# A mixed pipeline of convolution and feed-forward on one core: one level of Strassen's algorithm, operands streamed per 512-token block

## What was changed

The up product and the down product, the routed ones included, are each split in 2 x 2 quarters and computed with seven quarter products in place of eight (Strassen's algorithm in Winograd's form), for 8 blocks of 512 tokens. A unit is a pair of 128-column chunks of the intermediate size with their far halves; there are 10 per block. The seven products of a unit accumulate in three banks, and a bank is read (ACT `copy_first` and `first_quarter`, DVE `take`) before the next product adds to it. The results are relu'd, squared, summed to seven operands (`hop_sums`) and split (`hop_high`, `hop_low`). The seven weight operands of each unit are made once: those of up during the first four pairs' convolution, those of down during the first block's up units (`prep_diffs`, `prep_high`, `prep_low`). They are stored in DRAM, and loaded again for every block through a ring of four groups of five. Only four pairs are convolved before the first block; the other 28, four per block, are issued between the half products of down of the block before. The hidden values no longer go through DRAM. The rows' LayerNorm runs from SBUF during the up units of the next block.

The diff, cut to its core; a line of "..." marks what is left out:

```diff
+PRODUCTS = 7
+A_OP = (1, 4, 3, 2, 5, 6, 0)
+BANK = (0, 1, 2, 0, 1, 2, 1)
+UNITS = 10
+ROUTED = (2, 3)
+GROUPS = 28
...
+            def load_weights(B, gi):
+                n = GROUPS * B + gi
+                if n >= 4:
+                    m, B0 = (gi - 4) % GROUPS, B if gi >= 4 else B - 1
+                    if m < 14:
+                        sp.wait_ge(u_prod, 70 * B0 + 5 * m + 5)
+                    else:
+                        sp.wait_ge(d_half, 28 * B0 + 4 * ((m - 14) // 2) + 3 + m % 2)
+                if gi < 14:
+                    at = 5 * gi
+                else:
+                    at = 70 + 5 * (gi - 14)
+                s = group_slot(n)
+                sp.dma_start(ring[:, s:s + 5, :], wst.ap()[:, at:at + 5, :]).then_inc(w_in[n % 4], 16)
...
+            def hop_low(B, u):
+                q = UNITS * B + u
+                pool.wait_ge(hop_hi, 2 * q + 1)
+                pool.tensor_tensor(hops[:, u, 0:3, 1, :], Hq[:, u % 2, 1:4, :], hops[:, u, 0:3, 0, :],
+                                   ALU.subtract).then_inc(hop_loA, 1)
...
+            def prep_high(p):
+                b11, b12, b21, b22 = prep_blocks(p)
+                stage, scale = prep_stage(p), prep_scale(p)
+                if p >= UNITS:
+                    act.wait_ge(raw_in[p % 2], 16 * ((p - UNITS) // 2 + 1))
+                stage_free(act, p)
+                act.activation(shaped(stage[:, 0, 0, :], b11), b11, ACT.Copy, scale=scale)
+                act.activation(shaped(stage[:, 3, 0, :], b21), b21, ACT.Copy, scale=scale)
+                act.activation(shaped(stage[:, 5, 0, :], b22), b22, ACT.Copy, scale=scale).then_inc(prep_hi, 1)
+                act.wait_ge(prep_diff, p + 1)
+                act.activation(stage[:, 1, 0, :], prep_z[:, 3, :], ACT.Copy, scale=scale)
+                act.activation(stage[:, 2:7:2, 0, :], prep_z[:, 0:3, :], ACT.Copy, scale=scale).then_inc(prep_hi, 1)
...
+            def copy_first(B, u):
+                q, s = UNITS * B + u, u % 2
+                act.wait_ge(u_prod, 70 * B + 7 * u + 1)
+                if q >= 2:
+                    act.wait_ge(h_sums, 2 * (q - 1))
+                if u == 0:
+                    act.wait_ge(op_loS, 4 * B + 4)
+                act.activation(Hq[:, s, 0, :], bank[3 * s][:, 0:2 * P], ACT.Copy).then_inc(u_act, 1)
+            def first_quarter(B, u):
+                q, s = UNITS * B + u, u % 2
+                act.wait_ge(u_prod, 70 * B + 7 * u + 4)
+                if u == 0:
+                    act.wait_ge(op_loY, 2 * B + 2)
+                if q >= 2:
+                    act.wait_ge(hop_loA, q - 1)
+                if is_routed(u):
+                    act.activation(Hq[:, s, 2, :], bank[3 * s][:, 0:2 * P], ACT.Copy).then_inc(u_act, 1)
+                else:
+                    act.activation(Hq[:, s, 2, :], bank[3 * s][:, 0:2 * P], ACT.Relu, scale=s_c).then_inc(u_act, 1)
+            def three_quarters(B, u):
+                q, s = UNITS * B + u, u % 2
+                if is_routed(u):
+                    return
+                act.wait_ge(u_ev, 5 * q + 4)
+                link(act.activation(Hq[:, s, 1:4:2, :], Hq[:, s, 1:4:2, :], ACT.Relu, scale=s_c))
+                act.wait_ge(u_act, 2 * q + 2)
+                act.activation(Hq[:, s, 1:4, :], Hq[:, s, 1:4, :], ACT.Square).then_inc(h_ready, 1)
+            def last_quarter(B, u):
+                q, s = UNITS * B + u, u % 2
+                if is_routed(u):
+                    return
+                act.wait_ge(u_ev, 5 * q + 5)
+                link(act.activation(Hq[:, s, 0, :], Hq[:, s, 0, :], ACT.Relu, scale=s_c))
+                act.activation(Hq[:, s, 0, :], Hq[:, s, 0, :], ACT.Square).then_inc(h_ready, 1)
+            def hop_high(B, u, part):
+                q, s = UNITS * B + u, u % 2
+                if part == 0:
+                    if B == 0 and u == 8:
+                        act.wait_ge(down_stored[1], 16 * 4)
+                    if is_routed(u):
+                        act.wait_ge(r_mul, 4 * B + 2 * (u - ROUTED[0]) + 1)
+                    else:
+                        act.wait_ge(h_ready, h_count(B, u) + 1)
+                    act.activation(hops[:, u, 0:3, 0, :], Hq[:, s, 1:4, :], ACT.Copy).then_inc(hop_hi, 1)
+                else:
+                    act.wait_ge(h_sums, 2 * q + 2)
+                    act.activation(hops[:, u, 3:7, 0, :], Hq[:, s, 4:8, :], ACT.Copy).then_inc(hop_hi, 1)
...
+            def unit(B, u):
+                q, s = UNITS * B + u, u % 2
+                for i in range(PRODUCTS):
+                    gi, k5 = divmod(7 * u + i, 5)
+                    if k5 == 0:
+                        weights(B, gi)
+                    slot = group_slot(GROUPS * B + gi) + k5
+                    if u == 0:
+                        if i in (0, 3):
+                            pe.wait_ge(op_loX, 2 * B + 2)
+                        elif i in (1, 2):
+                            pe.wait_ge(op_loS, 4 * B + 3)
+                        elif i in (4, 5):
+                            pe.wait_ge(op_loS, 4 * B + 4)
+                        else:
+                            pe.wait_ge(op_loY, 2 * B + 2)
+                    if i == 0 and u >= 2:
+                        pe.wait_ge(u_act, 2 * (q - 2) + 2)
+                    elif i == 0 and B:
+                        pe.wait_ge(d_act, 4 * (B - 1) + 3 + s)
+                    elif i == 0 and u == 0:
+                        pe.wait_ge(masked, 8)
+                        pe.wait_ge(u_ready, 8)
+                    elif i == 1 and u >= 2:
+                        pe.wait_ge(u_ev, 5 * (q - 2) + 5)
+                    elif i == 1 and B:
+                        pe.wait_ge(d_ev, 10 * (B - 1) + 9 + s)
+                    elif i == 3:
+                        pe.wait_ge(u_act, 2 * q + 1)
+                    elif i >= 4:
+                        pe.wait_ge(u_ev, 5 * q + i - 3)
+                    wt = ring[:, slot, :].rearrange("p (a k m) -> p a k m", a=2, k=4)
+                    o = bank[3 * s + BANK[i]][:, 0:2 * P]
+                    for k in range(4):
+                        for n, (a, m) in enumerate(((0, 0), (0, 1), (1, 0))):
+                            ins = pe.matmul(o, wt[:, a, k, :], ops[:, A_OP[i], m, k, :], start=(i < 3 and k == n == 0),
+                                            stop=(k == 3 and n == 2), skip_group_check=True)
+                    ins.then_inc(u_prod, 1)
+            def half_product(B, h):
+                i, g, part = h // 4, h // 2 % 2, h % 2
+                gi = 14 + 2 * i + part
+                if g == 0:
+                    weights(B, gi)
+                if part == 0:
+                    if i == 0:
+                        pe.wait_ge(u_act, 2 * (UNITS * B + 8 + g) + 2)
+                    elif i == 1:
+                        pe.wait_ge(u_ev, 5 * (UNITS * B + 8 + g) + 5)
+                    elif i == 3:
+                        pe.wait_ge(d_act, 4 * B + g + 1)
+                    elif i >= 4:
+                        pe.wait_ge(d_ev, 10 * B + 2 * (i - 4) + g + 1)
+                o = bank[3 * g + BANK[i]][:, :]
+                for k5 in range(5):
+                    u = 5 * part + k5
+                    if i == 0 and g == 0:
+                        pe.wait_ge(hop_loA, UNITS * B + u + 1)
+                    if i == 1 and g == 0:
+                        pe.wait_ge(hop_loB, UNITS * B + u + 1)
+                    wt = ring[:, group_slot(GROUPS * B + gi) + k5, :].rearrange("p (a m) -> p a m", a=2)
+                    for n, (a, m) in enumerate(((0, 0), (0, 1), (1, 0))):
+                        ins = pe.matmul(o, hops[:, u, A_OP[i], a, g * P:g * P + P], wt[:, m, :],
+                                        start=(i < 3 and u == n == 0), stop=(u == UNITS - 1 and n == 2),
+                                        skip_group_check=True)
+                ins.then_inc(d_half, 1)
...
+            B_ = 64
+            turn(0, 0)
+            turn(0, 1)
+            for t in range(4):
+                convolve(t, 0)
+                convolve(t, 1)
+                if t < 3:
+                    turn(t + 1, 0)
+                    turn(t + 1, 1)
+                energy(t)
+            for B in range(BLOCKS):
+                for u in range(UNITS):
+                    unit(B, u)
+                    if u == 0:
+                        gate_logits(B)
+                    if u == 1:
+                        route_rows(B)
+                for h in range(GROUPS):
+                    half_product(B, h)
+                    if B + 1 < BLOCKS and h < 24:
+                        m, r = divmod(h, 6)
+                        t = 4 * B + 4 + m
+                        if r < 2:
+                            turn(t, r)
+                        elif r < 4:
+                            convolve(t, r - 2)
+                        elif r == 5:
+                            energy(t)
...
+            def prep_diffs(p):
+                b11, b12, b21, b22 = prep_blocks(p)
```

(257 more changed lines are left out.)

1304 lines of the change are left out of this document (638 added, 666 removed).

## What the kernel has to compute

```python
mask = (arange(L) < length[:, None])
u_m = u * mask[:, None, :]
y = irfft(rfft(u_m, n=2*L) * rfft(kernel, n=2*L), n=2*L)[..., :L]   # causal convolution, one kernel per channel
hidden = (y + u_m * D[:, None]) * mask[:, None, :]

logits = hidden @ gate_w                        # 1024 -> 8
routing_weights, _ = top_k(logits, 2)
h = relu(hidden @ up_w) ** 2                    # 1024 -> 2048
shared = h @ down_w                             # 2048 -> 1024
latent = (hidden @ fc1_w) @ expert_w            # 1024 -> 512 -> 512
routed = (latent * sum(routing_weights)) @ fc2_w  # 512 -> 1024
out = x + layernorm(shared + routed, gamma, beta)
```

## Where the time went without the edit

| | us |
|---|---|
| measured median | 2190.48 |
| span of the profiled execution | 2192.9 |
| TensorE (PE) busy | 2025.7 (92%) |
| VectorE (DVE) busy | 644.9 (29%) |
| ScalarE (ACT) busy | 517.3 (24%) |
| GpSimd (POOL) busy | 563.1 (26%) |
| transpose matmuls of the convolution, 512 | 35.6 |
| traffic | 144.08 MB, mean 66 GB/s |

### One profiled run, no edit

The page is one execution under the profiler, slowest core; times in us unless marked ns, Lnnn a source line. Parts: engine busy times, 40 slices in busy tenths (PEclk is TensorE's granted clock), DMA queues, the critical chain, the costliest instruction groups (busy, mean ns, idle before and its releaser), DMA issues.

```text
span 2192.9 us, 37367 instructions
## 1 busy us (share of the span) xinstructions
PE 2025.7 (92%) x14676; PEld 1362.0 (62%) x14676; DVE 644.9 (29%) x1414; ACT 517.3 (24%) x973; POOL 563.1 (26%) x528
## 2 busy tenths in 40 slices
PE   6477788799999999999999999999999999999997
PEld 3255555566666676667676767665766676666664
DVE  7678776610202021202121211121111211121212
ACT  4466655411102110212111212111211111111111
POOL 2145555411212121212121312121212121212121
PEclk9789999999999999999999999999999999999998
DMA  7488887620101010101010101010101010101010
GB/s 261 140 217 223 211 212 207 185 60 21 40 21 40 21 39 22 39 21 39 22 39 21 39 22 39 21 39 22 39 21 39 22 39 21 39 25 36 4 38 20
DMA packets 73464, 144.08 MB, mean 66 GB/s; under 512 B 12594, under 2 KB 47474, under 8 KB 72306
## 3 DMA queue, kind: packets, MB, share of 16 engines
q1 hardware_dynamic: 73330, 142.02, 23.4%
HBM read 108.14 MB, written 33.86 MB: 65 GB/s over the span
## 4 chain that ended last, share of the span: by engine, by line
PE 74%; DVE 3%; issue 2%; ACT 0%; DMA 0%; DVEq 0%; POOL 0%; SPq 0%; ACTq 0%; POOLq 0%
PE acc L1158 37%; PE up_ps L1158 36%; DVE stats L1277 1%; PE route_bank L1192 0%; DVE ln L1284 0%; PE route_bank L1211 0%; DVE ln L1281 0%; DVE route L1258 0%; DMA hid_tile<-hidden_pairs 0%; DVE r_buf L1266 0%; ACT ln L1131 0%; DVE mv L1279 0%; DVE ln L1283 0%; DVE ln L1226 0%; DVE ln L1286 0%
## 5 line engine op out<-in xcount | busy, mean ns | idle before, releaser
L1158 PE MATMUL up_ps<-hid_tile,weights 128*128 128x256 f16 x7680 | 900.8, 276 | 1.9 <-DVE r_buf L1266 1.9
L1158 PE MATMUL acc<-weights,h_hl 128*128 128x512 f16 x3840 | 874.8, 380 | 4.7 <-POOL h_hl L1085 4.7
L1158 PEld LDWEIGHTS up_ps<-hid_tile,weights 128*128 128x128 f16 x7680 | 758.0, 99 | 153.3 <-DVE r_buf L1266 4.0
L1158 PEld LDWEIGHTS acc<-weights,h_hl 128*128 128x128 f16 x3840 | 376.0, 98 | 401.2 <-issue 7.3
L1085 POOL TENSOR_TENSOR h_hl<-h,h_hl 128x256 f16<-128x256 f32 x320 | 223.3, 699 | 1188.1 <-ACT h_hl L1125 880.0
L1266 DVE SCALAR_TENSOR_TENSOR r_buf<-up_ps,relu_scale 128x256 f32<-128x256 f32 x256 | 107.7, 423 | 938.0 <-PE up_ps L1158 925.5
L1122 ACT ACTIVATE h<-r_buf 128x256 f32<-128x256 f32 x256 | 106.4, 416 | 988.4 <-DVE r_buf L1266 988.3
L838 PE MATMUL conv_ps<-uT,slab 128*128 128x512 f16 (+7 forms) x1536 | 225.2, 305 | 52.5 <-DMA slab<-k_padded 50.1
L838 PEld LDWEIGHTS conv_ps<-uT,slab 128*128 128x128 f16 x1536 | 136.6, 103 | 128.5 <-issue 61.9
L731 POOL TENSOR_TENSOR hid<-hid 128x512 f16<-128x512 f32 x64 | 102.0, 1593 | 105.0 <-ACT hid L764 105.0
L1093 POOL TENSOR_TENSOR weights<-weights,gamma 128x512 f32<-128x512 f32 x64 | 79.7, 1266 | 190.5 <-ACT weights L1137 190.5
(11 more groups left out here) (195 smaller groups left out, 815.6 us busy)
## 6 DMA issues: line engine op xcount, KB each, us to landing
slab<-k_padded SPq DMA_DIRECT2D x128, 256.0 KB, 5.7
hidden_pairs<-hid SPq DMA_DIRECT2D x32, 512.0 KB, 5.2
hid_tile<-hidden_pairs SPq DMA_DIRECT2D x32, 512.0 KB, 4.3
xr<-in_x SPq DMA_DIRECT2D x64, 256.0 KB, 3.9
out<-xr SPq DMA_DIRECT2D x64, 256.0 KB, 3.1
xn<-in_x SPq DMA_DIRECT2D x62, 256.0 KB, 4.3
weights<-in_L_ffn_up_w SPq DMA_DIRECT2D x4, 2048.0 KB, 22.9
weights<-in_L_ffn_down_w SPq DMA_DIRECT2D x1, 5120.0 KB, 15.3
```

The costliest lines, as they stand in the source:

```text
L1158: ins = pe.matmul(o, stat[a], mov[m], start=(first and n == 0), stop=(last and n == 2))
```

## A guess before measuring

TensorE was taken to bound the feed-forward stage. Start 235, products 1469, convolution 220, gate and routing 33, first block's operands 50, later waits 95, switches and last LayerNorm 40 summed to 2142 us; predicted 2145, range 2045 to 2245 us.

## Timing with the edit

Slower: a run takes 8.8% more time than it did.

The changed kernel takes 2383.78 us (median of four, 2380.03 to 2387.74), the kernel before on the same chip 2191.39 us. The ratio is 1.0881, 95% interval 1.0859 to 1.0904: slower by 8.8%, outside the range of 2045 to 2245 us and on the other side of the forecast. The profiled execution has a span of 2380.9 us.

What follows compares the result with a forecast made beforehand.

Steps and rivals of the forecast that it cites:

- its term for these waits: Later blocks' up units: the seventh product waits for an evacuation queued on VectorE, about 1.7 us in 56 units, 95 us.
- Seven products in place of eight remove 210 us: Feed-forward products on TensorE: 7/8 of 16 x 105 us remain, 1469 us, removing 210 us.
- The convolution of 28 pairs between down products: Convolution moved between the down products: 28 pairs cost about 220 us, and their waits of some 50 us vanish.
- The forecast's own 8.4 us for a pair: Convolution stage of the kernel before: TensorE busy 82% at clock 0.93, about 8.4 us for each pair.
- Gate and routing take 33 us: Gate and routing, as a term of the whole kernel's sum: 33 us.
- The weight stream hides: Weight loads: 36.7 MB per block of about 240 us, 153 GB/s, below the convolution stage's 214, expected to hide.
- The start is 235 us long: Before the first product: making ten units' weight operands, about 8 us of VectorE each, makes the start about 235 us.
- Making the down operands stretches block 0 by 50 us: First block's up units: ten more operand makings stretch units of 9.2 us of products by 5 us each, together 50.
- The strongest way to the other side, 2250 us: If SBUF sums cost 1.06 us per 512 columns everywhere, later units wait 3 us: 2250 us; chance of slower overall 0.29.
- The last rows, with the switches between stages, 40 us: Changes between up and down products plus the last rows' LayerNorm: 40 us together.

## Looking back

### Why the forecast of a faster kernel was wrong

**The main cause.** The changed kernel is slower because VectorE's sums of two operands in SBUF stand still while GpSimd works, and because the evacuations that TensorE needs are queued behind them. The step of the forecast that failed is its term for these waits: 95 us in the later up stages (an up stage is the ten units of a block with their up products), where the waits and the lower clock that came with them cost 263 us. With GpSimd's operations in the up stages of blocks 1 to 7 cut to 16 columns and nothing else changed, the kernel took 2171.8 us in place of 2383.8 us, where the kernel before takes 2189.9. The 256-column sums all took 0.42 us, where those beside a GpSimd operation had taken 1.5 to 2.6 us, VectorE's busy time in an up stage fell from 94.4 to 67.4 us at an equal number of instructions, and the stage from 133.7 to 104.3 us. Over seven stages that is 205 of the 211 us by which the span fell. This also crosses the 2190 us of before: with these operations short the time is 0.7% below that of the kernel before (interval 0.5 to 1.0), not 8.8% above. No sum, no evacuation and no matmul in the up stages of blocks 1 to 7 is recorded as waiting for a result of GpSimd, so it is not GpSimd's results that came late.

The Trainium skill, page "SBUF — State Buffer", section "SBUF: two separate sides", says that VectorE and GpSimd share a pair of ports as an exclusive lock, which an operation of VectorE with two SBUF inputs needs against a GpSimd operation that reads SBUF, for the whole instruction. This case agrees: sums with two SBUF inputs took 1.47, 2.60 and 2.45 us beside GpSimd operations of 1.65, 2.35 and 2.52 us, and 0.42 alone. The evacuations, with one input in PSUM, took 410 to 426 ns throughout the same stage, beside GpSimd or not.

**Point by point:**

- *Seven products in place of eight remove 210 us.* Right. With the clock full, a unit's 84 matmuls take 9.33 us, and the down products of the last block 90.8 us: 8 x (93.3 + 90.8) = 1473 us, against 1469 forecast.
- *The convolution of 28 pairs between down products costs about 220 us and waits for nothing.* Right. Down with four pairs took 121.5 to 123.0 us, without them 90.8: 31 us per block, 218 us for seven blocks. The forecast's own 8.4 us for a pair would make 235 us for 28; that was at a clock of 0.93, and 220 is about what it gives at the full clock, which the forecast did not say.
- *Gate and routing take 33 us.* Their matmuls took 2.8 us per block, 22 us in all.
- *The weight stream hides.* Right in all blocks but the first: no product of blocks 1 to 7 waits for it. At the first switch to the down products there is a wait of 27 us, and before the first up product one of 30 us, because those weights have only just been made and stored.
- *The start is 235 us long.* It took 260. The forecast named only the makings; storing the last operands and loading them back, a wait of 30 us before the first product, was left out.
- *Making the down operands stretches block 0 by 50 us.* Block 0's up stage took 192 us, 96 more than a stage of products and gate alone (9.33 x 10 + 2.8). With eight of the ten makings cut to 16 columns it took 149.9 us, 42 less, which makes about 53 for all ten (an estimate), so the term for the makings was sized right. The rest is the 27 us wait for the first down weights, which the forecast left out, and shorter waits and a lower clock (0.81 in this stage) that were not taken apart.
- *The seventh product of a unit waits 1.7 us in 56 units, 95 us in all.* This is the step that failed. That evacuations stand behind other work in VectorE's order was right; that this work runs at its own speed beside GpSimd was not. Seven later up stages took 935.6 us where products and gate need 96.1 each, 673: the waits and the lower clock they bring cost 263 us, not 95. TensorE's waits are 212 us of it, 3.0 us for each of the 70 units; the rest is the clock. The reasoning had put only the low halves and the rows' work in front of the third evacuation. A longer wait is that of the sixth product, 3.7 to 3.8 us where the sums are held. It stands behind four sums, to which the forecast's sum gave no wait. With GpSimd's operations short the seven stages' idle time was 61 us. With the rows' work moved behind the evacuations, and GpSimd untouched, the kernel still took 2304.9 us.
- *The strongest way to the other side, 2250 us.* It took the condition, sums at 1.06 us per 512 columns, for a property of sums in SBUF, and drew from it a wait of 3 us per later unit. A wait of that size was measured, but on another ground. The 1.06 us is a mean. In the trace before, the 64 additions behind it took from 0.68 to 1.75 us, with a median of 0.69: two that started while GpSimd was idle took 1.28 us together, and the next two, started during its multiplication by gamma, 2.81. So a sign of the hold stood in that trace before the change was made. Held sums of 256 columns took up to 2.6 us, since they last until the operation beside them has ended. The 2250 us were still too low by 134: what it left out is the wait in the units without rows' work, most of the clock's share, the longer start and the wait at the first down products.
- *The last rows, with the switches between stages, 40 us.* The last block's four rows took 49 us after the last product; it was about 15 us before, when a tile had two rows. The residual buffer is single, so each row's load waits for the output of the row before.

**Where the gain went.** Strassen's 210 us were given back in the later up stages (263 us), and the overlap of the convolution was paid with a longer start, a longer block 0 and longer last rows. With both the contention and the order of VectorE's work mended at the price of unmade columns, the kernel took 2154.5 us, 1.5% less than before. A version that does all of GpSimd's work without this contention was not tried.

### What to carry to other kernels

Before work is added to VectorE, look at what runs on GpSimd at that time: an operation of two SBUF inputs is to be costed up to the end of the operation beside it, plus its own time, and a mean duration well above that of an equal shape elsewhere (1251 against 422 ns here) is the sign. Read the shortest and the median beside the mean: here a mean of 1.06 us stood over a median of 0.69, and the long ones that were looked at stood beside GpSimd operations. In an engine that works in order, what TensorE waits for goes first and sums, statistics and residuals behind it; count everything that stands between one evacuation and the next against the products that cover it. A saving in matmuls that asks another engine for a chain of additions per product is worth what is left of that cover, not the share of matmuls saved.

### What the runs showed of the hardware

- A held VectorE operation shows its wait as a longer duration, and not as idle time: in blocks 1 to 7 the list of waits has none of the sums on GpSimd (only the maximum over the next pair's masked x waits for it), while 27 us of VectorE's 94 us of busy time per up stage vanish once GpSimd's operations are short.
- The hold lasts until the operation beside it ends, whatever the columns of the held one: 256 columns took 1.47 us beside a low half of 768 columns and 2.3 to 2.6 us beside an operation of 1024, each ending 0.3 us after its neighbour. In the kernel with the new order on VectorE and ScalarE, an operation of a single column took 1.83 us beside one of 1024, and 0.22 us otherwise. A held low half of 1024 columns ended 1.1 us after its neighbour, which is near the 1.23 us that it takes alone.
- It goes the other way too: a GpSimd operation of 1024 columns took 2.34 us with nothing beside it, 2.52 when it was issued behind a held sum of 256 columns, and 3.33 when it was issued behind a held low half of 1024.
- TensorE's clock fell with gaps of a few microseconds, in these traces: after an idle time of 3.77 us, 12 matmuls of 256 columns took 2.74 us, against 1.48 at the full clock; after others of 3.73 to 3.75 us they took from 1.48 to 2.74. In the stage as a whole, 30.7 us of idle time went with a clock of 0.94, 8.9 us of it with 1.00.
